# A transformer with a recurrent cell behind it: loads in parts, and the quantiser on groups of 16 tokens

## The edit

The prelude no longer waits for one semaphore of 14 loads. Each group of loads has its own; the condition and its weight are issued first, the input goes in two halves, and some loads are issued by ScalarE. The condition is multiplied into eight copies of the weight (`wb`) in place of the input (`xm`). Each group of four sequences is scaled as soon as its matmuls are done, two sequences on VectorE and two on ScalarE. The preparation of the cell's weights stands at the end of the first unit.

```diff
-            for dst, src in ((xf[:], xT), (cnd[:, 0, :], condT), (wc_s[:], w_cond), (base_tab[:], tables),
...
-                sp.dma_start(dst, src).then_inc(loaded, 16)
+            sp.dma_start(cnd[:, 0, :], condT).then_inc(ld_cond, 16)
+            sp.dma_start(wc_s[:], w_cond).then_inc(ld_cond, 16)
+            for g in range(NG):
+                sp.dma_start(xf[:, GB * g:GB * g + GB, :], xT[:, GB * g:GB * g + GB, :]).then_inc(ld_x[g], 16)
+            sp.dma_start(base_tab[:], tables).then_inc(ld_tab, 16)
...
-            pe.wait_ge(dve_at, 13)
             pe.wait_ge(ready, 1)
-            for half in range(2):
...
+            for b in range(B):
+                if b % GB == 0:
+                    pe.wait_ge(ld_x[b // GB], 16)
+                pe.wait_ge(wb_ready, b + 1)
+                for half in range(2):
+                    mm = pe.matmul(big[64 * half:64 * half + 64, 2 * (b // 4), 256 * (b % 4):256 * (b % 4) + 256],
+                                   wb[:, b, 64 * half:64 * half + 64], xfull[:, b, 1 - half:1 - half + T],
...
-            dve.wait_ge(loaded, 16 * N_LOADS)
+            dve.wait_ge(ld_cond, 16 * 2)
...
             for b in range(B):
-                link(dve.tensor_scalar(xm[:, b, 1:T + 1], xf[:, b, :], cnd[:, 1, b:b + 1], None, ALU.mult))
...
+                dve.tensor_scalar(wb[:, b, :], wc_s[:], cnd[:, 1, b:b + 1], None, ALU.mult).then_inc(wb_ready, 1)
```

```diff
-                    input_part(k, blk, piece - 2)
+                    half, t0 = (piece - 2) // 2, 16 * (piece % 2)
+                    pe.matmul(out[:, t0:t0 + 16, half, :], cellx[:, D * half:D * half + D],
+                              xf[:, :, TB * blk + t0:TB * blk + t0 + 16].rearrange("p b t -> p t b"),
+                              start=False, stop=False, skip_group_check=True)
...
-                if 1 <= t <= QSTEPS:
-                    if k == 0:
-                        quantise(t - 1, 4, wq_s[:], 0)
-                    else:
-                        quantise(t - 1, 16, states, QSTEPS * k)
...
+                if 1 <= r <= QSTEPS:
+                    quantise(r - 1, m - 1)
+                if r == 15 and m > 1:
+                    finish(m - 2)
             for i in range(QSTEPS):
-                quantise(i, 16, states, QSTEPS * NC)
-            turned(NC - 1)
-            finish(NC - 1)
+                quantise(i, GROUPS - 1)
+                if i == 5:
+                    finish(GROUPS - 2)
+            finish(GROUPS - 1)
...
-TURN_AT = 16
-OUT_AT = 21
+PIECES_AT = (4, 6, 8, 10, 12, 14)
+GROUPS = T // 16
```

More of the change, by code:

```diff
@@ L91, in build @@
         bank_h = [low[:, 1, :], low[:, 0, :], low[:, 1, :]]
-        xf = sb("xf", [P, B, T])
+        xfull = sb("xfull", [P, B, T + 1])
+        xf = xfull[:, :, 1:T + 1]
         x = sb("x", [P, NG, NW + 1, GB, W])
@@ L193, in build @@
         ready = sem("ready")
-        loaded = sem("loaded")
+        ld_cond = sem("ld_cond")
+        ld_x = [sem(f"ld_x{g}") for g in range(NG)]
+        ld_tab = sem("ld_tab")
+        ld_id = sem("ld_id")
+        ld_small = sem("ld_small")
+        ld_cell = sem("ld_cell")
+        squared = sem("squared")
+        wb_ready = sem("wb_ready")
+        mm_cond = sem("mm_cond")
+        mm_x = sem("mm_x")
+        x_first = [sem(f"x_first{g}") for g in range(NG)]
+        masks_ready = sem("masks_ready")
+        cell_set = sem("cell_set")
         dve_at = sem("dve_at")
-        pe_at = sem("pe_at")
         act_at = sem("act_at")
@@ L207, in build @@
         fin_ready = sem("fin_ready")
-        stored = sem("stored")
-        N_LOADS = 14
+        stored = [sem(f"stored{j}") for j in range(4)]
         UNITS = [(l, c, g) for l in range(L) for c in range(NC) for g in range(NG)]
@@ L271, in _ @@
             load_w2(0)
+            for dst, src in ((cellx[:], w_cell[0:P, :]), (cellh[:], w_cell[P:2 * P, :]), (cellb[:], b_cell),
+                             (bo_s[:], b_out), (h0[:], condT),
+                             (wq_s[:], w_out.rearrange("o (k j) -> o k j", k=4))):
+                sp.dma_start(dst, src).then_inc(ld_cell, 16)
             def more(u):
@@ L302, in _ @@
                     load_w2(UNITS[z + 1][0])
[L304 to L307, removed]
+            for m in range(GROUPS):
+                sp.wait_ge(fin_ready, m + 1)
+                sp.dma_start(outT[:, P * m:P * m + P], fin[:, P * (m % 4):P * (m % 4) + P]).then_inc(stored[m % 4], 16)
+            for j in range(4):
+                sp.wait_ge(stored[j], 16 * (GROUPS // 4))
         @block.gpsimd
         def _(pool):
[L312 to L318, removed]
+            pool.memset(consts[:, 2:3], 1e-8)
             pool.memset(warm[:], 1.0)
+            pool.memset(xfull[:, :, 0], 0.0)
             pool.memset(floor[:], 1e-24)
@@ L324, in _ @@
             pool.memset(consts[:, 0:1], float(9.5 * np.log(2.0)))
-            pool.memset(consts[:, 1:2], 1e-5)
-            pool.memset(consts[:, 2:3], 1e-8).then_inc(ready, 1)
+            pool.memset(consts[:, 1:2], 1e-5).then_inc(ready, 1)
+            for g in range(NG):
+                pool.memset(kT[g][:, 0], 0.0)
+            pool.memset(v[1][:, 0, :], 0.0)
+            pool.memset(x1[:, :, 0], 0.0)
+            pool.memset(spread_w[:], 1.0 / D)
+            pool.memset(ones[:], 1.0).then_inc(ready, 1)
             for n in names:
@@ L395, in finish @@
                 pool.wait_ge(xf_ready, done + 3)
-            pool.wait_ge(loaded, 16 * N_LOADS)
+            pool.wait_ge(ready, 2)
+            pool.wait_ge(ld_tab, 16 * 2)
             make_tables(0)
-            pool.wait_ge(ready, 2)
+            pool.wait_ge(mm_x, 3)
+            pool.memset(v[0][:, 0, :], 0.0).then_inc(ready, 1)
             for i in range(N + 3):
@@ L428, in _, with last_tokens @@
         def _(pe):
-            pe.wait_ge(dve_at, 5)
-            pe.matmul(low[:, 0, 0:B], wc2[:], cnd[:, 2, :], start=True, stop=True).then_inc(pe_at, 1)
-            pe.wait_ge(dve_at, 13)
+            pe.wait_ge(squared, 2)
+            pe.matmul(low[:, 0, 0:B], wc2[:], cnd[:, 2, :], start=True, stop=True).then_inc(mm_cond, 1)
             pe.wait_ge(ready, 1)
-            for half in range(2):
-                rows = slice(64 * half, 64 * half + 64)
+            for b in range(B):
[5 more added lines that the diff above has]
+                                   wb[:, b, 64 * half:64 * half + 64], xfull[:, b, 1 - half:1 - half + T],
+                                   start=True, stop=True, skip_group_check=True)
+                if b % GB == GB - 1:
+                    mm.then_inc(mm_x, 1)
+            def last_tokens():
                 for b in range(B):
[L437 to L440, removed]
+                    mm = pe.matmul(low[64:P, 1, b:b + 1], wb[:, b, 64:P], xfull[:, b, T:T + 1], start=True, stop=True,
+                                   skip_group_check=True)
+                mm.then_inc(mm_x, 1)
             def warm(n):
@@ L574, in starts @@
                 return u is not None and (u == 0 or UNITS[u - 1][0] != UNITS[u][0])
-            pe.wait_ge(ready, 2)
+            pe.wait_ge(x_first[0], 4)
             for i in range(N + 3):
                 a, b, t, z = stages(i)
+                if i == 1:
+                    pe.wait_ge(masks_ready, 3)
+                    pe.wait_ge(ready, 3)
                 if b is not None:
@@ L601, in _ @@
                     project("Q0", 0, a)
+                if i == 0:
+                    last_tokens()
                 if t is not None:
@@ L652, in _ @@
                         pe.wait_ge(s["cp_K1"], after(a - 1))
+                    if i == 0:
+                        pe.wait_ge(x_first[1], 5)
                     turn("K0", 2, a)
@@ L685, in _ @@
                     narrow(z)
[L687 to L696, removed]
@@ L698, in input_piece @@
-            def input_piece(k, blk, piece):
+            def input_piece(blk, piece):
+                bank = 512 * (blk % 2)
+                out = big[:, 0, bank:bank + 512].rearrange("p (t q b) -> p t q b", q=2, b=B)
                 if piece < 2:
-                    input_bias(blk, piece)
-                else:
-                    input_part(k, blk, piece - 2)
-            def turn_states(k, j):
-                return pe.matmul(big[:, 1, P * j:P * j + P], hist[:, k * CH + 16 * j:k * CH + 16 * j + 16, :].rearrange(
-                    "p t b -> p (t b)"), half_id[:], start=True, stop=True, skip_group_check=True)
@@ L708, in turn_quantised @@
[L708 to L721, removed]
+                    pe.matmul(out[:, :, piece, :], cell_diag[:, D * piece:D * piece + D],
+                              ones[:].rearrange("p (t b) -> p t b", b=B),
+                              start=(piece == 0), stop=False, skip_group_check=True)
+                else:
+                    half, t0 = (piece - 2) // 2, 16 * (piece % 2)
+                    pe.matmul(out[:, t0:t0 + 16, half, :], cellx[:, D * half:D * half + D],
```

(172 more changed lines are left out.)

74 lines of the change are left out of this document (23 added, 51 removed).

## The computation

```python
# 1. conditioned projection
ys = y * (1 / sqrt(128))
d = rsqrt(einsum('bi,io->bo', ys * ys, weight * weight) + 1e-8)
u = einsum('bsi,io->bso', x * ys[:, None, :], weight) * d[:, None, :]
# 2. six layers: local attention (16 heads of 64, windows of 32), gated feed-forward
for i in range(6):
    u = attn_layer(shift_tokens(u), ...) + u      # half of the features comes
    u = ffn_layer(shift_tokens(u), ...) + u       # from the token before
x = x + u
# 3. recurrent cell, one step for each of the 256 tokens
m = concat([x_t, h]) @ weight + bias
g, c = sigmoid(m[:, :128] + 1), tanh(m[:, 128:])
h = g * h + (1 - g) * c                           # h is the cell's output
# 4. quantise h and w_out in blocks of 32 features to a 6-bit grid, then
x = x + dequant(h) @ dequant(w_out).T + bias
```

## Baseline

| | before |
|---|---|
| median of 3 runs | 2050.4 us (2044.74 to 2054.73) |
| the profiled execution: its time, and its span | 2066.44 us, 2064.6 us |
| granted TensorE clock, mean | 0.977 |
| busy: TensorE, VectorE, GpSimd, ScalarE | 1912.0, 1570.3, 1246.1, 1036.0 us |
| layers, first projection to last residual | about 35 to 1765 us |
| a quiet step of the cell | 1.09 us |
| VectorE on 128x512: wide form, short form | 0.69 us, 0.43 us |
| VectorE on 128x128, `tensor_scalar` | 0.23 us |
| final addition on 128x512 | 1.07 us |

### One profiled run, no edit

How to read it: one execution, slowest core, us unless ns; L and a number is a source line. 1 busy time by engine, 2 the same in 40 slices (tenths; PEclk the granted TensorE clock), 3 DMA queues, 4 the chain that set the end, 5 groups by cost and what they waited for, 6 DMA issues and landing times.

```text
span 2064.6 us, 102503 instructions
## 1 busy us (share of the span) xinstructions
PE 1912.0 (93%) x46435; PEld 1260.3 (61%) x46618; DVE 1570.3 (76%) x2521; ACT 1036.0 (50%) x1797; POOL 1246.1 (60%) x1531
## 2 busy tenths in 40 slices
PE   3899999999999999999999999999999988999996
PEld 1466666666666666666766666666667665444443
DVE  3788888888888888888888888887888872354554
ACT  1556565565556565656565656565556552111111
POOL 2877777777667776767777767776778760000000
PEclk9899999999999999999999999999999997999998
DMA  3010111110101010111001110011010100000000
GB/s 111 13 44 24 44 46 52 45 44 24 64 34 61 27 45 23 65 44 45 34 34 54 44 54 34 34 44 54 34 55 28 40 34 22 2 2 7 7 8 7
DMA packets 22673, 76.87 MB, mean 37 GB/s; under 512 B 3680, under 2 KB 5216, under 8 KB 21984
## 3 DMA queue, kind: packets, MB, share of 16 engines
q1 hardware_dynamic: 22240, 70.30, 9.2%
HBM read 18.91 MB, written 1.05 MB: 10 GB/s over the span
## 4 chain that ended last, share of the span: by engine, by line
PE 89%; issue 4%; DVE 2%; ACT 0%; POOL 0%; DVEq 0%; POOLq 0%; ACTq 0%
PE big L453 25%; PE big L505 14%; PE big L462 8%; PE low L519 8%; PE big L445 7%; PE low L559 7%; PE big L481 7%; PE big L727 4%; PE low L569 3%; PE big L475 2%; PE low L528 1%; PE low L534 1%; PE big L695 1%; PE big L718 0%; PE big L705 0%
## 5 line engine op out<-in xcount | busy, mean ns | idle before, releaser
L453 PE MATMUL big<-wqkv_s,x 128*128 128x512 f32 x1152 | 566.7, 622 | 20.8 <-issue 11.4
L337 POOL TENSOR_TENSOR rot<-rot 128x1024 f32<-128x1024 f32 x192 | 453.5, 2362 | 67.2 <-DVE rot L1016 66.8
L359 POOL TENSOR_TENSOR rot<-rot,rn 128x1024 f32<-128x1024 f32 x192 | 365.6, 1904 | 11.6 <-POOL rn L353 0.2
L505 PEld LDWEIGHTS big<-v,probT 32*32 32x32 f32 x24576 | 261.8, 104 | 162.5 <-issue 122.4
L505 PE MATMUL big<-v,probT 32*32 32x64 f32 x24576 | 308.6, 225 | 42.2 <-issue 37.4
L453 PEld LDWEIGHTS big<-wqkv_s,x 128*128 128x128 f32 x1152 | 208.2, 194 | 209.4 <-issue 183.8
L799 ACT ACTIVATE sq<-big 128x1024 f32<-128x1024 f32 x192 | 196.8, 1025 | 161.4 <-PE big L453 161.4
L1015 DVE TENSOR_TENSOR rot<-big,tab 128x1024 f32<-128x1024 f32 x192 | 232.9, 1213 | 43.9 <-ACT sq L799 34.9
L1025 DVE TENSOR_REDUCE ss<-sq 128x16 f32<-128x1024 f32 x192 | 229.6, 1214 | 18.2 <-ACT sq L799 16.8
L1016 DVE TENSOR_TENSOR rot<-big,tab 128x1024 f32<-128x1024 f32 x192 | 232.7, 1212 | 0.0
L1052 DVE STREAM_TRANSPOSE oT<-big 128x1024 f32<-128x1024 f32 x96 | 119.5, 1245 | 142.1 <-PE big L505 142.0
(11 more groups left out here) (127 smaller groups left out, 2612.5 us busy)
## 6 DMA issues: line engine op xcount, KB each, us to landing
kT<-kT SPq DMA_DIRECT2D x48, 512.0 KB, 3.4
v<-v SPq DMA_DIRECT2D x48, 512.0 KB, 3.5
wqkv_s<-wk SPq DMA_DIRECT2D x6, 512.0 KB, 3.5
wqkv_s<-wq SPq DMA_DIRECT2D x6, 512.0 KB, 3.5
wqkv_s<-wv SPq DMA_DIRECT2D x6, 512.0 KB, 3.7
wo_s<-wo SPq DMA_DIRECT2D x6, 512.0 KB, 3.5
w_s<-w SPq DMA_DIRECT2D x6, 341.0 KB, 3.1
w_s<-w SPq DMA_DIRECT2D x6, 192.0 KB, 2.5
```

What stands on the lines that cost most here:

```text
L337: pool.tensor_tensor(rot[:, buf, :], rot[:, buf, :], rot2[:, buf, :], ALU.add).then_inc(s["add_" + name], 1)
L359: pool.tensor_tensor(kv_order(rot[:, buf, :]), kv_order(rot[:, buf, :]), rn[:, t, :].unsqueeze(2).broadcast_to([P, HEADS, DH]), ALU.mult). ...
L453: mm = pe.matmul(big[:, slot, 512 * half:512 * half + 512], x[:, g, 2 * c + w].rearrange("p b i -> p (b i)"), wqkv_s[:, INNER * k + 512 * ...
L505: mm = pe.matmul(big[32 * row:32 * row + 32, slot, 256 * b + 64 * q:256 * b + 64 * q + 64], probT[32 * b:32 * b + 32, w, h % 2, h // 2, ha ...
```

## Forecast, written ahead of the run

The prediction took the kernel's start to wait for the last of 14 loads, and the cell's overfull steps and serial tail to cost time; 20 + 5.8 + 1 + 7.3, about 34 us, gave 2016 us, range 2007 to 2028.

## Timing with the edit

New time over old: 0.9863, so faster.

| | before | after |
|---|---|---|
| median (lowest to highest) | 2050.8 us (2044.7 to 2054.7), 4 runs | 2023.1 us (2016.2 to 2026.0), 4 runs |
| ratio, 95% interval | | 0.9863 (0.9828 to 0.9898) |
| profiled execution: span, mean granted clock | 2064.6 us, 0.977 | 2023.8 us, 0.978 |
| first projection of the layers | 34.63 | 12.59 |
| first tanh to last tanh of the cell | 286.2 us | 280.1 us |

The change takes off 27.7 us by the medians, 1.4%. The two profiled executions differ by more, 40.8 us, because that of before was slow for its kernel (2066.4 against a median of 2050.8). What follows takes the gains from the stretches that the change touches, and not from the spans.

A forecast was written before the change was run, and what follows sets the result against it.

The forecast's parts named there:

- The cell, predicted 5.8 + 1: Recurrent cell: half-width pieces save 0.42 us in about 14 steps, 5.8 us; three large final additions give another 1.
- The tail, predicted 7.3: Behind the last step: 13.6 us of serial work on 512 columns becomes about 6.3 on 128, 7.3 less.
- The estimates for 128 columns: Tail: wide operations shrink from 0.69 to about 0.29 us, others from 0.43 to 0.23.
- The prelude, predicted 20: Start of the kernel: no longer waiting for the last of 14 loads gives about 20 us.
- The first projection: Start of the layers: first projection at 14.5 us instead of 34.63; 11.5 before allowing for weights and table travelling simultaneously.
- may give back up to 1 more: First unit: the nine operations preparing the cell move there and may give back up to 1 us more.
- The way to the other side: Cell: quantiser operations in 224 of 256 steps lengthen each by 0.42 us, 2116 us; slower given 0.01.

## Review

### Why the prediction held within its range and missed in one term

The kernel went from 2050.8 to 2023.1 us, 27.7 us less. The prediction said 2016 us, 34 less, in a range of 2007 to 2028. The main cause is shown: the gain is two independent halves. With the new prelude alone the kernel took 0.9925 of the time before (0.9896 to 0.9953, 15.4 us less), and with the new cell, quantiser and tail alone 0.9937 (0.9903 to 0.9970, 12.9 us less). The product is 0.9862, and the whole change measured 0.9863; an agreement as close as that is chance, since each ratio is uncertain by 0.003. The medians of the same runs lie 9.2 and 9.8 us below that of before, so the size of each half is known to some 5 us only.

**The cell, predicted 5.8 + 1, found 6.2.** The prediction said that an input part of 256 columns lengthens its step from 1.09 to 1.51 us, and that half the columns would fit into the wait for the other engines. That was right. The 14 steps of 1.50 us are gone and the step with a piece takes 1.10 us: 14 x 0.41 = 5.7. The final additions had cost 0.27 us in three steps, 0.8, where the prediction took 1. All other steps became 0.0013 us longer on average, which gives back 0.3.

**The tail, predicted 7.3, found 7.6.** From the last result of the cell to the end went from 17.0 to 9.4 us. The stretch that the prediction added up, from the quantiser's first operation to the issue of the store, gave 7.05 of it (13.55 to 6.50), a little less than forecast. The rest is the last store, which is a quarter as large and ends 0.6 us sooner after its issue; the prediction had left that out. The estimates for 128 columns were 0.29 us for the wide form and 0.23 for the short one, and the trace shows both.

**The prelude, predicted 20, found 14 to 16 a few units on: the term that was mis-sized.** Two parts of it missed, in opposite directions. The first projection was put at 14.5 us, because weights and tables travel at the same time as the input; it came at 12.59, so 22.0 us were won there (34.63 to 12.59). But then VectorE waited for the small matmuls of the last tokens, which stand behind Q's projection, and Q's weights were 0.95 us late; that cost 1.2.

The larger miss was the step that the preparation of the cell's weights, nine small operations of VectorE that moved from the prelude to the end of the first unit, "may give back up to 1 more" there. The prediction gave no row for that 1 and did not take it off its 20. Before, eight of the nine took 2.1 us and one 0.23. In the first unit the nine took 6.0 us, since two that had taken 0.23 us each now took 2.25 and 1.80. Each of the two began while GpSimd was at work on an SBUF tile of 128x1024 and ended within 0.09 us of the end of GpSimd's operation. With the same operations moved to places where GpSimd was idle, they took 0.22 and 0.23 us, the second unit's first rotation started 5.1 us earlier (43.16 in place of 48.23), and the transposes of Q behind it 3.9 us earlier (46.81 in place of 50.69). That settles why the operations were slow.

The Trainium skill, SBUF — State Buffer, section "Who interferes with whom", has a rule for this: a `tensor_scalar` can run in a mode that takes both of VectorE's port pairs, one of which is GpSimd's, and whoever issues first holds it for the whole instruction while the other is blocked. The trace agrees, 0.23 us against 2.25 and 1.80. It agrees as well in what is not blocked: two reductions (`tensor_reduce`) of an SBUF tile of 128x1024 took 2.34 us together from 50.51, though GpSimd worked on a tile of that size from 50.67 to 53.03; one took 1.21 at 38.80 with GpSimd idle, in the kernel with the preparation moved.

The wait of TensorE behind these operations cost more than its length. TensorE was idle for 6.35 us, its granted clock was 0.50 (its level of 1.2 GHz) from about 49.0 to 59.2 us, and the eight matmuls of the next projection took 6.42 us. With the preparation moved the idle time was 2.25 us, the clock stayed at 1.00, and the same matmuls took 3.70. So the third unit (unit 2, counted from 0) began 7.4 us later than it could, at 74.6 in place of 67.2. The prediction had no term for the clock. In the changed kernel the lead over before fell from 20.8 us at the start of unit 1 to 14.7 at unit 2 and 13.6 at unit 3, and stood at 16.2 at unit 9.

Adding what the traces show, 13.6 to 16.2 for the prelude some units on, 6.2 for the cell and 7.6 for the tail, gives 27 to 30 us, against 27.7 by the medians. The sum of 34 was too high by the prelude's term, 4 to 6 us; the other terms missed by 0.6 and 0.3, in opposite directions. The layers, whose work the change left alone, differ by more between executions (1676 to 1693 us), so that the total came so near the sum of these stretches is partly luck.

**The way to the other side**, to a slower kernel, was that the quantiser's operations, now in 224 of the 256 steps, would each lengthen theirs. None did: the longest distance between two tanh is 1.11 us. An operation of 0.28 us on VectorE fits into its wait for ScalarE, of which 0.45 us is still left behind it.

What stays open: the 4 us that the preparation costs in the first unit are seen until unit 9, but not in the time of the whole kernel (2023.55 us with it moved against 2023.1). Of two units compared between two executions, one took 2.3 us and the other 4.5 us longer where its mean granted clock was 0.95 and not 1.00. Such units come at other places in each execution, four to eight of them; they cover an effect of this size. They don't explain all of the spread: the kernel before had six of them and its layers took 1693 us, the new prelude alone had eight and took 1684. Why TensorE pauses in one unit and not in another is not known.

### What to carry to other kernels

Work that moves out of a quiet prelude into a pipeline must be priced at its new place. On VectorE that means asking what GpSimd does at that time: here a `tensor_scalar` of 0.23 us became one of 2.25 us. Where GpSimd was idle and VectorE waited anyway (1720.6 to 1722.7 us, with 0.83 us of waiting left behind them), eight of the nine took their 2.1 us and held nobody up. And a wait of TensorE is to be priced with the clock behind it: 6.35 us of idle time were followed by some 10 us at half the clock. In a chain of short steps look for the few steps that are longer than the rest: cutting the filler of 14 steps in half took all of its cost away, not half. A serial tail shrinks with the size of the last group, as long as the earlier groups fit under the steps.

### What the runs showed of the hardware

An instruction that is held up by another engine appears in the profile as a long instruction and not as idle time: `center_w` was recorded as busy for 2.25 us. The sign to look for is one operation of one shape with very different durations, and its end beside the end of an operation of GpSimd.

TensorE's clock falls after pauses even in the dense middle of a kernel: after 1.84 us without work, ended at 791.62, the granted clock was 0.50 from 793.0 to 796.0. After 6.35 us without work in the first units it stayed there for some 10 us. A pause of 2.25 us at another place left it at 1.00, so the length of one pause alone doesn't decide.

The layers, whose matmuls didn't change, took between 1676 and 1693 us (from TensorE's transposes of the rotated Q of unit 1 to the first tanh) in the profiled executions of the five kernels; the two of them with the old prelude took 1693 and 1676. A single pair of profiled executions can thus differ by over 15 us with the same program in that stretch: here their spans differed by 40.8 us, where the medians differed by 27.7.
